# Weight-preparation stores move to the GpSimd DMA queue, transposed-weight loads move to the SyncE queue

## The diff under test

The stores of `gen_prep` are issued on the GpSimd queue in place of SyncE's, behind the loads of the same generator. The three weight loads of `gen_projembed` are issued on the SyncE queue in place of GpSimd's. Nothing that is computed or moved changes.

```diff
@@ gen_prep
                 if wname == "wo":
                     for j in range(CK):
-                        dma("sync", wT_s[wname][j][:, i * 128:(i + 1) * 128],
+                        dma("gpsimd", wT_s[wname][j][:, i * 128:(i + 1) * 128],
                             T[stg][:, j * 128:(j + 1) * 128],
                             reads=[stg], writes=[f"{wname}Ts{i % 2}"], no_waw=True)
                 else:
-                    dma("sync", wT_s[wname][i], T[stg][:, 0:DM], reads=[stg],
+                    dma("gpsimd", wT_s[wname][i], T[stg][:, 0:DM], reads=[stg],
                         writes=[f"{wname}Ts{i % 2}"], no_waw=True)
@@ gen_projembed
             for wname in ("wq", "wk", "wv"):
-                dma("gpsimd", T[f"{wname}t{B}"][:], wT_s[wname][j],
+                dma("sync", T[f"{wname}t{B}"][:], wT_s[wname][j],
                     reads=[f"{wname}Ts0", f"{wname}Ts1"], writes=[f"{wname}t{B}"])
```

## The computation

```python
xn = _layernorm(x, axis=-1)
q = jnp.einsum('bsc,oc->bso', xn, wq)   # 16 heads of 64; k and v likewise
q_mag, k_mag = jax.nn.softplus(q), jax.nn.softplus(k)
q_embed = jnp.stack([q_mag * cos(qp), q_mag * sin(qp)], -1)   # k_embed likewise, with a bias in the angle
attn = jax.nn.softmax(q_embed @ k_embed.T / D ** 0.5, axis=-1)
attention = jnp.einsum('bsc,oc->bso', attn @ v, wo)
# ffn: three cycles of a 1024-1024-512-256-1 gelu net that gates out += coupling * twist(out)
```

## The kernel as it stood

| what | before |
| --- | --- |
| median time (4074.3 to 4080.62, 2 runs) | 4077.46 us |
| time of the profiled execution | 4080.05 us |
| its span, slowest core (core 7) | 4078.3 us |
| PE (TensorE) busy | 2654.1 us, 65% |
| ACT (ScalarE) busy | 1643.6 us, 40% |
| DVE (VectorE) busy | 1403.5 us, 34% |
| POOL (GpSimd) busy | 66.2 us, 2% |
| SyncE queue (q1, hardware) | 163.16 MB, 13.4% of 16 DMA engines |
| GpSimd queue (q0, software) | 27.80 MB, 3.8% of 16 DMA engines |

### Profiler output for the unedited kernel

One profiled execution on the slowest core, in us unless ns is written; L12 is line 12 of the kernel. 1 busy time (PEld: TensorE's weight loads), 2 busy tenths in 40 slices (PEclk: granted clock), 3 DMA queues, 4 the chain that ended last, 5 costly groups with the idle time before them and its releaser, 6 DMA issues.

```text
span 4078.3 us, 35781 instructions; the slowest of 8 cores (4045.4 to 4078.3 us)
## 1 busy us (share of the span) xinstructions
PE 2654.1 (65%) x10486; PEld 1084.2 (27%) x10486; DVE 1403.5 (34%) x2359; ACT 1643.6 (40%) x2082; POOL 66.2 (2%) x128
## 2 busy tenths in 40 slices
PE   0437777676777976567424576677767886766664
PEld 0213222232222233223212222232222212322322
DVE  5344233322332323333345333312333142333333
ACT  2206665566655022222123465566656701222221
POOL 0000000000000000000000000000000000000000
PEclk9859888898887577778666788888888956777777
DMA  6541010000000132121143010000000003022121
GB/s 155 127 86 41 11 24 24 23 23 6 19 19 6 42 86 67 44 85 51 64 134 99 24 26 21 24 13 21 21 17 17 5 13 78 31 93 72 42 83 57
DMA packets 81299, 193.23 MB, mean 47 GB/s; under 512 B 25559, under 2 KB 28632, under 8 KB 81112
## 3 DMA queue, kind: packets, MB, share of 16 engines
q1 hardware_dynamic: 66328, 163.16, 13.4%
q0 software_dynamic: 14784, 27.80, 3.8%
HBM read 134.27 MB, written 41.94 MB: 43 GB/s over the span
## 4 chain that ended last, share of the span: by engine, by line
PE 46%; DVE 22%; DMA 13%; issue 11%; ACT 5%; SPq 1%; DVEq 1%; POOL 0%; ACTq 0%; POOLq 0%
PE ps_w L170 24%; PE ps_s L170 14%; PE ps_pv L170 8%; DVE stream L170 6%; DMA xt<-x 4%; ACT pt L170 3%; DMA tmp<-qmag 3%; DMA xt<-ffn_s 3%; DVE vp L170 2%; DVE qh L170 2%; DVE ke L170 1%; DMA ke<-kmag 1%; DMA w1t<-cnw 1%; DVE tmp L170 1%; SPq L170 1%
## 5 line engine op out<-in xcount | busy, mean ns | idle before, releaser
L170 ACT ACTIVATE pt<-ps_s,cpool 128x1024 bf16<-128x1024 f32 x1024 | 1085.1, 1113 | 803.6 <-PE ps_s L170 800.1
L170 PE MATMUL ps_pv<-pt,vp 128*65 128x512 bf16 x2048 | 664.2, 408 | 286.8 <-DVE tmpB L170 226.0
L170 PE MATMUL ps_s<-qh,ke 128*128 128x512 bf16 x2048 | 664.2, 408 | 103.1 <-ACT pt L170 80.3
L170 PEld LDWEIGHTS ps_pv<-pt,vp 128*65 128x65 bf16 x2048 | 236.1, 118 | 569.5 <-issue 379.7
L170 PEld LDWEIGHTS ps_s<-qh,ke 128*128 128x128 bf16 x2048 | 173.7, 103 | 473.6 <-issue 397.2
L170 ACT ACTIVATE h<-ps_w,b1f 128x512 bf16<-128x512 f32 x192 | 132.0, 687 | 352.8 <-PE ps_w L170 352.8
L170 PE MATMUL ps_w<-ofm,w1t 128*128 128x512 bf16 x1024 | 253.9, 411 | 10.7 <-ACT ofm L170 10.7
L170 ACT CAST ofm<-ps_w 128x128 bf16<-128x128 f32 x256 | 49.6, 279 | 463.1 <-PE ps_w L170 463.1
L170 PE MATMUL ps_w<-ident,sbf 128*128 128x128 bf16 x512 | 64.8, 306 | 245.7 <-DVE sbf L170 245.7
L170 DVE COPY rowstg<-ps_pv 1x1024 f32<-1x1024 f32 x32 | 39.1, 1222 | 440.0 <-PE ps_pv L170 439.8
L170 DVE CAST vp<-ps_w 128x64 bf16<-128x64 f32 x512 | 115.7, 226 | 181.8 <-PE ps_w L170 153.9
(11 more groups left out here) (119 smaller groups left out, 2629.8 us busy)
## 6 DMA issues: line engine op xcount, KB each, us to landing
xt<-x SPq DMA_DIRECT2D x128, 512.0 KB, 4.0
ffn_s<-xt SPq DMA_DIRECT2D x32, 512.0 KB, 2.6
xt<-ffn_s SPq DMA_DIRECT2D x32, 512.0 KB, 4.0
out<-stream SPq DMA_DIRECT2D x32, 512.0 KB, 3.0
ke<-kmag SPq DMA_DIRECT2D x32, 256.0 KB, 3.6
qh<-qmag SPq DMA_DIRECT2D x32, 256.0 KB, 4.1
tmp<-qmag SPq DMA_DIRECT2D x32, 256.0 KB, 3.4
wqt<-wqT_s POOLq DMA_DIRECT2D x16, 256.0 KB, 3.0
```

The lines of the kernel that those rows point to most:

```text
L170: inst = getattr(engine, op.method)(*op.args, **op.kwargs)
```

## Timing with the edit

Slower: a run takes 2.0% more time than it did.

The changed kernel takes 4157.68 us (median of 11 runs); the kernel before, in the same comparisons, 4074.81 us (median of 10). Some executions are slow, with a lower granted clock on four or all eight cores (three of the 11 here, at 4240 to 4331 us), and every ratio in this text counts only the others. The ratio is 1.020, 95% interval 1.019 to 1.0211: slower, by 82.9 us between the medians, and the interval lies across the 2% line, so whether the change costs more or less than 2% is open. The predicted time was 4180 us, with a range of 4125 to 4215 us.

The account below looks back on a forecast made before the run. From about 146 to 303 us the kernel was taken as bound by weight preparation's loads, transposes and casts, interleaved with the first projection. The terms 70 + 48 - 15 = 103 us more led to 4180 us, range 4125 to 4215.

Parts of the forecast that it names:

- the lost prefetch: Weight preparation: each load stands behind the previous block's store, which waits for casts, so each load's landing is exposed.
- The q, k and v blocks: Weight preparation, 17 blocks loaded between 146.0 and 242.8 us: from 5.7 to 9.8 us each, 70 us more.
- the flight: Within a q, k or v block: the load's time to landing, put at 5.3 us.
- the work of the projection: Projection matmuls falling between the two halves of a q, k or v block: about 1.2 us.
- The wo blocks: Eight blocks, about 247 to 303 us: eight stores ahead of each next load, 7 to 13 us each, 48 us more.
- The credit for the freed SyncE queue: SyncE's embedding copies no longer stand behind stores that wait for casts: perhaps 15 us off.
- The moved weight loads: In attention: they stay early enough, as SyncE has nothing pending when their buffers come free; no cost.
- strongest case against itself: Matmuls and embedding waits fill load landings, freed SyncE repays the rest: 4095 us; chances: faster 0.02, within 2% 0.30.

## Review

### Why the forecast was right

The measured 4158 us lie in the range of 4125 to 4215 us, 22 us below the 4180 named. Whether the loss is more than 2%, for which the forecast gave 0.68, the ratio of 1.020 (1.019 to 1.0211) leaves open.

**The cause.** The loss is the lost prefetch of the preparation loads. On the GpSimd queue each load of a weight block came to stand behind the store of the block before it; that store waits for the block's casts out of PSUM, and in the trace the load goes out right behind it, never ahead. The first exp of attention starts 83.75 us later, and from there on the kernel takes no longer than before. With all stores left on that queue and only the next load issued ahead of them, the kernel took 4054 us, 13 us less than the kernel before timed beside it (4067 us). With every DMA on its old queue and only that wait added to the loads, it took 46 us more than those 4067. The trace shows the lap: flight of the load 4.35 us, transposes, two casts of 0.7 us, and the two issues, 7.75 us from load to load with nothing beside it. The Trainium skill, "DMA: Bandwidth & Descriptors", section "Anatomy of one DMA", says that a semaphore wait happens on the issuing sequencer before dispatch; the trace agrees, with GpSimd's queue idle for 6.67 us ahead of a store, released by the cast, and the load right behind it.

**The q, k and v blocks.** The forecast said 17 blocks would go from 5.7 to 9.8 us each, 70 us. Measured: 16 blocks from 6.0 to 9.6 us, 57 us. The mechanism was right, and the size of a lap nearly so, in part by luck: the flight was taken at the longest median of before (5.3 us) where it was 4.4 us in the lap shown, and the work of the projection at 1.2 us a lap where it added some 1.9 us (9.6 less 7.75). The term was 13 us too large mostly because one block too many was counted (4 us) and because the time before was taken over 17 loads of which the first two were issued back to back, as 5.7 in place of 6.0 us (5 us); the lap itself, 9.8 in place of 9.6 us, makes the other 3 us.

**The wo blocks.** The forecast said 13 us each in place of 7, 48 us in all. Measured: 12.0 us each, and 28.7 us more in all from the first wo load to the first exp. A lap was 1 us too large, and two things were missed. Attention starts when the last block's transposes are through TensorE, so the last block's eight stores (4.3 us) and its casts are not waited for: seven laps count, and the flight of one load. And the time of this stretch before was 61 us by the first exp, not 56.

**The credit for the freed SyncE queue.** The forecast took 15 us off, as the copies for the embedding no longer stand behind stores that wait. In the changed kernel none of it can be seen: the 2 us by which the 16 blocks' first load goes out earlier are within the spread of the cores. The chain of waits tells why. Before, from 146 to 304 us, SyncE's issues and the two copies for the embedding were 22% of the chain; in the changed kernel, from 144 to 388 us, none of them is among its thirteen largest items, and the preparation loads have gone from some 10% of it to 44%. A credit of about this size does appear where the prefetch is kept: with the load issued ahead, the first exp started at 289.7 us in place of 304.1, and the kernel was 13 us faster than the one before. But no run shows that the freed SyncE queue alone brings it, for that kernel differs from the one before in the place of its loads and weight loads too; with the weight loads alone moved, the first exp came 5 us earlier (median of the cores). So 70 + 48 - 15 = 103 us was said, and 57 + 29 - 2 = 84 us came. The sum is as near as it is partly because the errors went against each other: the two losses were 32 us too large, the credit 13 us.

**The moved weight loads.** The forecast said that in attention they stay early enough. That held in the changed kernel (the third exp comes 3.0 us after the first, with no wait for weights between them). It held because the wo stores left that queue in the same change. With the weight loads alone moved to SyncE, TensorE waited 8.6 us for the second pair's weights, behind the wo stores; with the stores alone moved to GpSimd it waited 7.24 us for the same reason, and that kernel's ratio to the one before was 1.024 (1.0214 to 1.0266) where the full change's was 1.020. Moving both kept the weight loads and the stores on different queues.

**The way not taken.** The forecast's strongest case against itself was that projection matmuls and embedding fill the loads' flight and the freed SyncE queue repays the rest, for 4095 us. They fill part of it: TensorE's waits for the 16 loads of q, k and v are 3.8 us each, those for the eight wo loads 11.1 us. But every one of these 24 loads was waited for, 61.5 and 88.6 us in all, and the freed SyncE queue repaid nothing that can be seen.

The Trainium skill, "DMA: Bandwidth & Descriptors", section "Issuing engines are not separate DMA queues", says that starting DMAs on several engines only saves "the time on the sequencer it takes to initiate the DMA". The trace does not test this for bandwidth; the casting load of a k block lands in 4.7 us where it took 5.3 before. But the choice of the engine also sets which waits a DMA stands behind, and that was worth 83 us here.

### What to carry to other kernels

Before a DMA is put on another queue, write down that queue's order with what each entry waits for: a prefetch is only as early as the latest wait ahead of it in its queue. A store waits for the end of a block's work and a load for its beginning, so issue the next loads ahead of the stores or keep the two on different queues. Here that order alone turned +83 us into -13 us. Look at every DMA on both queues: the weight loads, too, were 7 to 9 us late wherever they shared a queue with the wo stores.

### What the runs showed that was not expected

- The 64 stores of wo (128 rows of 256 bytes each) cost 0.53 us each to issue on the GpSimd queue, and their median time to landing there was 1.7 us, against 3.5 us on SyncE. The profile page's count of packets under 512 bytes fell from 25559 to 17367, by 8192 = 64 x 128; why the GpSimd queue's packets are not counted there was not looked into.
- Two kernels, each with one half of the change, gained a wait of 7 to 9 us that the whole change does not have.
